# GpSimd takes over a subtraction in the neighbour stage of a four-layer graph network

**Trace summary.** The page is one execution under the profiler, slowest core; times in us unless marked ns, Lnnn a source line. Parts: engine busy times, 40 slices in busy tenths (PEclk is TensorE's granted clock), DMA queues, the critical chain, the costliest instruction groups (busy, mean ns, idle before and its releaser), DMA issues. The chain is left out here.

```text
span 22535.4 us, 707661 instructions
## 1 busy us (share of the span) xinstructions
PE 19611.4 (87%) x195280; PEld 9429.7 (42%) x195280; DVE 16696.7 (74%) x32974; ACT 18875.7 (84%) x34148; POOL 14542.6 (65%) x14546
## 2 busy tenths in 40 slices
PE   4499999999999999999999999999997777766844
PEld 1344443444434444344444444344443444446714
DVE  1488887888878888788888888788885666674182
ACT  1499999999999999999999999999996777553342
POOL 1288887888878888788877888788885555400000
PEclk6799999999999999999999999999998777788967
DMA  6611112111121111211122111211111111312433
GB/s 174 217 61 61 61 61 83 61 61 62 61 82 62 61 61 61 83 61 61 61 77 67 61 61 62 83 61 62 61 61 58 64 64 64 102 67 100 149 130 112
DMA packets 902473, 1761.41 MB, mean 78 GB/s; under 512 B 182713, under 2 KB 642176, under 8 KB 868960
## 3 DMA queue, kind: packets, MB, share of 16 engines
q1 hardware_dynamic: 898487, 1714.23, 23.9%
q0 software_dynamic: 3744, 44.28, 0.6%
HBM read 1545.38 MB, written 212.41 MB: 78 GB/s over the span
## 5 line engine op out<-in xcount | busy, mean ns | idle before, releaser
L940 POOL TENSOR_TENSOR a_probs_t<-a_probs_t,a_adj_f 128x512 f32<-128x512 f32 (+2 forms) x9216 | 12435.1, 1376 | 2740.9 <-ACT a_probs_t L1129 2695.3
L1077 DVE CUSTOM_DVE_ANT_1 a_unused<-a_score,a_adj 128x832 bf16<-128x832 f32 x12288 | 12024.5, 1020 | 2629.0 <-PE a_score L970 2608.4
L1137 ACT ACTIVATE a_probs_t<-a_probs_t 128x512 f32<-128x512 f32 (+2 forms) x9984 | 7542.9, 798 | 0.4 <-POOL a_probs_t L940 0.3
L992 PE MATMUL a_turn<-a_q,a_k 64*128 64x512 f32 (+1 forms) x19968 | 6338.2, 463 | 252.9 <-DMA a_q<-q_planes 82.9
L970 PE MATMUL a_score<-a_k_max,a_q_max 64*128 64x416 f32 x24576 | 5796.8, 399 | 251.6 <-DMA a_q_max<-q_planes 146.1
L1129 ACT ACTIVATE a_probs_t<-a_turn 128x512 f32<-128x512 f32 (+2 forms) x9216 | 5855.4, 690 | 42.0 <-PE a_turn L992 22.4
L1021 PE MATMUL a_acc<-a_probs_t,a_v 128*9 128x256 f32 x79872 | 5631.9, 381 | 2.5 <-ACT a_probs_t L1137 1.6
L1122 ACT ACTIVATE a_probs_t<-a_turn 128x512 f32<-128x512 f32 (+1 forms) x6912 | 4759.8, 703 | 229.7 <-PE a_turn L1003 202.5
L992 PEld LDWEIGHTS a_turn<-a_q,a_k 64*128 64x128 f32 (+1 forms) x19968 | 2807.5, 184 | 3450.1 <-issue 1092.3
L970 PEld LDWEIGHTS a_score<-a_k_max,a_q_max 64*128 64x128 f32 x24576 | 2472.1, 185 | 1692.5 <-issue 847.7
L1003 PE MATMUL a_turn<-a_adj_t,a_thrice_b 128*32 128x512 bf16 x30720 | 2796.9, 389 | 42.2 <-DMA a_adj_t<-a_adj_split 42.2
(11 more groups left out here) (277 smaller groups left out, 12316.8 us busy)
## 6 DMA issues: line engine op xcount, KB each, us to landing
a_k_max<-k_planes SPq DMA_DIRECT2D x1536, 208.0 KB
a_k<-k_planes SPq DMA_DIRECT2D x1536, 208.0 KB
a_v<-v_tiles SPq DMA_DIRECT2D x768, 117.0 KB
hop_rows_in<-in_adj_dram SPq DMA_DIRECT2D x50, 1663.5 KB
b_k_max<-k_planes SPq DMA_DIRECT2D x256, 208.0 KB
b_k<-k_planes SPq DMA_DIRECT2D x256, 208.0 KB
a_q_max<-q_planes SPq DMA_DIRECT2D x1536, 32.0 KB
a_q_max<-q_planes SPq DMA_DIRECT2D x3072, 16.0 KB
```

Of the source, the lines that this page charges most:

```text
L940: pool.tensor_tensor(ring_of(tiles), ring_of(tiles), adj_of(tiles), ALU.add).then_inc(added_pool, 1)
L992: mm = pe.matmul(turn[0:n, SLOTS.index(("Q", w)) % TURNS, 0:CROWS], k_op[p][rows, i * 128:i * 128 + n], q_op[p][rows, :], start=True, stop ...
L1077: dve.tensor_tensor_reduce(out=unused[0:ROWS, k % 2], in0=score[k % 2][0:ROWS, :, 0:PIECE], in1=adj_rows[0:ROWS, j].rearrange("q (s n) -> ...
L1137: act.activation(ring_of(tiles), ring_of(tiles), ACT.Exp, scale=2.0).then_inc(raised, 1)
```

**Old kernel.**

| | before |
|---|---|
| median time (3 runs) | 22528.26 us |
| the profiled execution, its time | 22537.06 us |
| its span | 22535.4 us |
| mean granted TensorE clock | 0.922 |
| first and last start of a distance pass (line 1951) | 21504.8 and 22045.7 us |
| end of the first replacement (line 1969, tile 0) | 21536.5 us |
| end of the sum of tile 23 (line 1976) | 22042.0 us |
| first start of the next stage (line 1826) | 22183.34 us |
| GpSimd, two inputs, 128x512 float32 (line 940) | 1285 ns |

**Task.**

```python
sq = jnp.sum(z * z, axis=-1)
d2 = sq[:, None] + sq[None, :] - 2.0 * (z @ z.T)
d2 = jnp.maximum(d2, 0.0)
S = jnp.sqrt(d2 + 1e-10)
S = jnp.exp(-S / (2.0 * sigma))          # sigma = 1
order = jnp.argsort(-S, axis=-1)
ranks = jnp.argsort(order, axis=-1)
S = jnp.where(ranks < k, S, 0.0)         # k = 4
A2 = S + A
out = _lap_mul(A2, x) @ W2 + b2
```

**Patch.**

`near` (the distances) gets three buffers in place of two, and `others` (the row with the kept ones replaced) two in place of one. The subtraction moves from VectorE to GpSimd, with its operands and its result in `others`. GpSimd does it for tile t-2 in turn t, after its copy for tile t. VectorE's turn is now the distances of tile t, the sum of tile t-2, and the maximum and the replacement of tile t-1. The loops are unrolled by six instead of two.

```diff
--- before.py
+++ after.py
@@ -1849,8 +1849,8 @@
 
         adj_in = sb("s_adj_in", [128, 2, N])
         squares = sb("s_squares", [128, 2, N])
-        near = sb("s_near", [128, 2, N + TOP - KEEP])
-        others = sb("s_others", [128, N + TOP - KEEP])
+        near = sb("s_near", [128, 3, N + TOP - KEEP])
+        others = sb("s_others", [128, 2, N + TOP - KEEP])
         top = sb("s_top", [128, 2, TOP])
         own_t = sb("s_own_t", [128, 2, 128])
         own_square = sb("s_own_square", [128, 2, 1])
@@ -1862,8 +1862,19 @@
         dotted, subtracted, clamped = sem("s_dotted"), sem("s_subtracted"), sem("s_clamped")
         rooted, near_ready, stepped = sem("s_rooted"), sem("s_near_ready"), sem("s_stepped")
         ends_made, kept, graph_ready = sem("s_ends_made"), sem("s_kept"), sem("s_graph_ready")
-        passed_dve, passed_pool = sem("s_passed_dve"), sem("s_passed_pool")
+        passed_dve, passed_pool, summed = sem("s_passed_dve"), sem("s_passed_pool"), sem("s_summed")
         block = ctx.enter_context(nc.Block())
+
+        def tiles_by_three(eng, body, end=RT):
+
+            sixes = (RT - 4) // 6
+            for t in range(2):
+                body(t, t % 2, t % 3)
+            with eng.Fori(0, sixes) as six:
+                for j in range(2, 8):
+                    body(six * 6 + j, j % 2, j % 3)
+            for t in range(6 * sixes + 2, end):
+                body(t, t % 2, t % 3)
 
         @block.sync
         def _(sp):
@@ -1884,14 +1895,25 @@
 
         @block.gpsimd
         def _(pool):
-            def body(t, p):
+            def leave_kept(t, p, r):
+
                 n = width(t)
+                pool.wait_ge(stepped, t * 3 + 3)
+                pool.sem_inc(passed_pool, 1)
+                pool.tensor_tensor(others[0:n, p, 0:N], near[0:n, r, 0:N], others[0:n, p, 0:N], ALU.subtract) \
+                    .then_inc(kept, 1)
+
+            def body(t, p, r):
+                if not isinstance(t, int) or t < RT:
+                    n = width(t)
+                    if after(t, 2):
+                        pool.wait_ge(dotted, t * NP - NP)
+                        pool.sem_inc(passed_pool, 1)
+                    pool.tensor_copy(own_t[:, p, 0:n], gram.xt[:, node_rows(t)]).then_inc(own_ready, 1)
                 if after(t, 2):
-                    pool.wait_ge(dotted, t * NP - NP)
-                    pool.sem_inc(passed_pool, 1)
-                pool.tensor_copy(own_t[:, p, 0:n], gram.xt[:, node_rows(t)]).then_inc(own_ready, 1)
-
-            tiles(pool, body)
+                    leave_kept(t - 2, p, (r + 1) % 3)
+
+            tiles_by_three(pool, body, end=RT + 2)
 
         @block.tensor
         def _(pe):
@@ -1919,74 +1941,79 @@
                 act.activation(squares[0:n, p, :], gram.square_along[0:n, :], ACT.Identity,
                                bias=own_square[0:n, p]).then_inc(squares_ready, 1)
 
-            def body(t, p):
+            def body(t, p, r):
                 n = width(t)
                 act.wait_ge(clamped, t + 1)
-                act.activation(near[0:n, p, 0:N], near[0:n, p, 0:N], ACT.Sqrt).then_inc(rooted, 1)
+                act.activation(near[0:n, r, 0:N], near[0:n, r, 0:N], ACT.Sqrt).then_inc(rooted, 1)
                 act.wait_ge(rooted, t + 1)
-                act.activation(near[0:n, p, 0:N], near[0:n, p, 0:N], ACT.Exp, scale=-0.5) \
+                act.activation(near[0:n, r, 0:N], near[0:n, r, 0:N], ACT.Exp, scale=-0.5) \
                     .then_inc(near_ready, 1)
                 if not isinstance(t, int) or t < RT - 1:
                     add_squares(t + 1, 1 - p)
 
             add_squares(0, 0)
-            tiles(act, body)
+            tiles_by_three(act, body)
 
         @block.vector
         def _(dve):
-            for p in range(2):
-                dve.memset(near[:, p, N:], -1.0).then_inc(ends_made, 1)
-            dve.wait_ge(ends_made, 2)
+            for r in range(3):
+                dve.memset(near[:, r, N:], -1.0).then_inc(ends_made, 1)
+            dve.wait_ge(ends_made, 3)
 
             def take_square(t, p):
                 dve.tensor_copy(own_square[0:width(t), p], column_of(gram.square, t)).then_inc(square_ready, 1)
 
-            def distances(t, p):
+            def distances(t, p, r):
                 n = width(t)
                 dve.wait_ge(squares_ready, t + 1)
+                if after(t, 3):
+                    dve.wait_ge(kept, t - 2)
+                    dve.sem_inc(passed_dve, 1)
                 if not isinstance(t, int) or t < RT - 1:
                     take_square(t + 1, 1 - p)
                 for b, (a, w) in enumerate(pieces):
                     dve.wait_ge(dotted, t * NP + (b + 1))
-                    dve.scalar_tensor_tensor(out=near[0:n, p, a:a + w], in0=dots[0:n, b % 6, 0:w], scalar=-2.0,
+                    dve.scalar_tensor_tensor(out=near[0:n, r, a:a + w], in0=dots[0:n, b % 6, 0:w], scalar=-2.0,
                                              in1=squares[0:n, p, a:a + w], op0=ALU.mult, op1=ALU.add) \
                         .then_inc(subtracted, 1)
                 dve.wait_ge(subtracted, t * NP + NP)
-                dve.tensor_scalar(near[0:n, p, 0:N], near[0:n, p, 0:N], 0.0, 1e-10, ALU.max, ALU.add) \
+                dve.tensor_scalar(near[0:n, r, 0:N], near[0:n, r, 0:N], 0.0, 1e-10, ALU.max, ALU.add) \
                     .then_inc(clamped, 1)
 
-            def keep(t, p):
-                n, base = width(t), t * 5
+            def find_kept(t, p, r):
+                n, base = width(t), t * 3
                 dve.wait_ge(near_ready, t + 1)
                 dve.sem_inc(passed_dve, 1)
-                dve.max(top[0:n, p, :], near[0:n, p, 0:N]).then_inc(stepped, 1)
+                dve.max(top[0:n, p, :], near[0:n, r, 0:N]).then_inc(stepped, 1)
                 dve.wait_ge(stepped, base + 1)
 
                 dve.sem_inc(passed_dve, 1)
                 dve.memset(top[0:n, p, KEEP:], -1.0).then_inc(stepped, 1)
                 dve.wait_ge(stepped, base + 2)
                 dve.sem_inc(passed_dve, 1)
-                dve.match_replace(others[0:n, :], top[0:n, p, :], near[0:n, p, :], 0.0).then_inc(stepped, 1)
-                dve.wait_ge(stepped, base + 3)
-                dve.tensor_tensor(near[0:n, p, 0:N], near[0:n, p, 0:N], others[0:n, 0:N], ALU.subtract) \
-                    .then_inc(stepped, 1)
+                dve.match_replace(others[0:n, p, :], top[0:n, p, :], near[0:n, r, :], 0.0).then_inc(stepped, 1)
+
+            def add_kept(t, p):
+                n = width(t)
                 dve.wait_ge(loaded[p], count(t, p))
-                dve.wait_ge(stepped, base + 4)
+                dve.wait_ge(kept, t + 1)
                 dve.sem_inc(passed_dve, 1)
-                dve.tensor_tensor_reduce(out=adj_in[0:n, p, :], in0=near[0:n, p, 0:N], in1=adj_in[0:n, p, :],
+                dve.tensor_tensor_reduce(out=adj_in[0:n, p, :], in0=others[0:n, p, 0:N], in1=adj_in[0:n, p, :],
                                          scale=1.0, scalar=0.0, op0=ALU.add, op1=ALU.add,
                                          accum_out=own_sum[0:n, p]).then_inc(graph_ready, 1)
                 dve.wait_ge(graph_ready, t + 1)
-                dve.tensor_copy(column_of(row_sums, t), own_sum[0:n, p]).then_inc(stepped, 1)
-
-            def body(t, p):
+                dve.tensor_copy(column_of(row_sums, t), own_sum[0:n, p]).then_inc(summed, 1)
+
+            def body(t, p, r):
                 if not isinstance(t, int) or t < RT:
-                    distances(t, p)
-                if after(t, 1):
-                    keep(t - 1, 1 - p)
+                    distances(t, p, r)
+                if after(t, 2):
+                    add_kept(t - 2, p)
+                if after(t, 1) and (not isinstance(t, int) or t <= RT):
+                    find_kept(t - 1, 1 - p, (r + 2) % 3)
 
             take_square(0, 0)
-            tiles(dve, body, end=RT + 1)
+            tiles_by_three(dve, body, end=RT + 2)
 
 
 def store_output(nc, sem, x_rows, out):
```

**After the run.** The kernel needs nearly the same time, 0.15% less.

The changed kernel takes 22496.03 us (22486.15 to 22511.19, 22 runs) against 22528.42 us for the kernel before (22 runs): 32.4 us less, a ratio of 0.9985 with a 95% interval of 0.9979 to 0.9991. The two profiled executions show the same inside the stage. From GpSimd's first copy to the first activation of the next stage it lasted 683.34 us before (21501.30 to 22184.64) and 653.56 us after (21504.60 to 22158.16), 29.8 us less.

A forecast was written before the change was run, and what follows sets the result against it. VectorE, held by GpSimd's subtraction, was to bound the neighbour stage: 7.5 + 1.9 (clamp) + 3.8 (sum, copies) + 7.7 (maximum, replacement) = 20.9 us a tile, a gain of about 12 us; forecast 22515 us, between 22485 and 22540.

The forecast's parts named there:

- VectorE sets the pace: Neighbour stage: a tile takes VectorE about 21.65 us, and ScalarE, TensorE and GpSimd wait for it.
- the end follows the sum of tile 23: Stage end: the last tile's load waits for the sum of tile 23, which ended at 22042.0 before the change.
- The later place of the sum: Neighbour stage: tile 23's sum now comes after the distances of tile 25, and was forecast to end at 22030.4.
- The gain is less than the 3.62 us a tile: VectorE's turn: the sum would wait for GpSimd's 7.3 us subtraction, with only distances and clamp in between; period 20.9 us.
- The clamp is held until GpSimd is done: VectorE's clamp: reading in both lanes, it takes turns with GpSimd at a read path, so its 1.9 us follow the subtraction.
- a fast clamp beside GpSimd: Alternative for VectorE's clamp: it runs beside GpSimd; period 19.0 us, gain 57 us, time 22471 us; no separate chance given.
- the length of GpSimd's subtraction: GpSimd's moved subtraction: 2.15 ns an element, which makes 7.3 us for 3327 elements.
- The 6.7 us that the prediction gave as the lower end: GpSimd's subtraction: if it takes 6.7 us, the gain is up to 26 us instead of about 12.
- The way to slower: VectorE's small copy or first distance pass is held too: period 25 us, time 22615 us; chance of slower 0.10.

**Why the prediction was right in its outcome and short in its size.**

**What came out.** 22515 us was forecast, a gain of 12 to 13 us, most likely within 0.2%. The gain is 32.4 us, 0.14%: inside the stated range and within 0.2%, but more than twice the number.

**The main cause.** VectorE gets rid of 3.62 us a tile, but now loses most of it again waiting for GpSimd, whose subtraction takes almost twice as long (6.07 or 7.2 us) and holds VectorE's clamp until it ends. The measured tiles say it in three steps: 21.65 us before; 21.06 us with the new order, buffers and loop but the subtraction still on VectorE; 17.39 us with GpSimd subtracting only half of each row, so that VectorE never waits for it; 20.13 us with the whole subtraction on GpSimd.

**VectorE sets the pace, and the end follows the sum of tile 23: right.** Before the change VectorE was busy for 477 of 511 us of the stage (21504 to 22015). The last load still runs from its issue to the last sum in 66.0 us (66.1 before), and the stage's 29.8 us are the 29.7 us by which the sum of tile 23 ended earlier (511.0 us after the start of the stage against 540.7).

**The later place of the sum costs something once: right.** The first sum comes 44.3 us into the stage instead of 39.0, a loss of 5.3 us. It is repaid by 1.52 us a tile (21.65 to 20.13), 35.0 us over 23 tiles.

**The gain is less than the 3.62 us a tile, because GpSimd takes longer than the work that VectorE has in between: right, and it is the main cause of how small the gain is.** With GpSimd subtracting only half of each row and all else as changed, the kernel was 89.6 us faster than before in place of 32.4. The 57 us between them (63.3 us between the two stages in the traces, 653.56 and 590.22 us) are what waiting for the whole subtraction costs.

**The clamp is held until GpSimd is done: right.** The clamp, which takes 1.89 us alone, was on record for 5.12 us where the subtraction took 7.20 us, and for 3.99 us where it took 6.08; each time it ended about 1.75 us after it. With the clamp written as a pass with one input from SBUF and one from PSUM, 3.62 us alone, it was not held: it took 3.62 us beside the subtraction, a tile took 19.1 to 19.2 us whether GpSimd's subtraction was short or long, and the kernel was 47.7 us faster than before. With a clamp at half the speed the kernel's gain was 15 us larger. The intervals of the two gains overlap (27 to 70 us and 20 to 47 us), but the stages in the traces, 635.8 us against 653.6, say the same. The alternative that the prediction priced, a fast clamp beside GpSimd, with a gain of 57 us, did not come. The Trainium skill, "SBUF — State Buffer", section "Who interferes with whom", states both sides, that a VectorE operation in a 2-port mode and GpSimd block each other for the whole instruction, and that one with at most one SBUF input outside these modes does not contend. The clamps at 5.12 and 3.62 us agree.

**The step that failed: the length of GpSimd's subtraction.** The prediction took 7.3 us for every tile, from 2.15 ns an element in other stages, which gave 20.9 us a tile. That nearly holds for 14 of the 26 tiles (7.2 us, and 20.74 us from one turn's first distance pass to the next, 21722.06 to 21742.80). The other 12 took 6.07 us, and their turns 19.6 us. The mean tile was 20.13 us, and 23 x (20.9 - 20.13) = 17.7 us is nearly the whole of the miss in the end of the sum of tile 23 (529.1 us into the stage forecast, 511.0 measured). Of these 17.7 us, 23 x (20.74 - 20.13) = 14.0 us come from the short subtractions, and 3.7 us from a turn that was forecast 0.16 us too long even with the long one: above all, the sum starts 1.68 us after GpSimd's end where the prediction put the clamp's full 1.9 us. With only the addresses changed so that, by the sizes in the kernel, each row of `near` (the distances) begins 12 bytes past a multiple of 64 and each row of `others` (the subtraction's other input and its output) at one, all 26 took 6.08 us, and the kernel was 45.7 us faster than before. The 6.7 us that the prediction gave as the lower end, for a gain of 26 us, is close to the mean of the 26 (6.68 us).

**A part of the gain has nothing to do with GpSimd, which the prediction did not say.** With the subtraction put back on VectorE and the rest left as changed, the stage in the trace was 9.0 us shorter than before (a tile 21.06 us in place of 21.65). The kernel's time, 9.4 us lower with a ratio of 0.9987 to 1.0006, agrees but doesn't prove it. Of the 0.59 us a tile, 0.19 are a wait between the subtraction and the sum and 0.17 an idle spell at the end of the loop's body in every second tile, both of which are gone; the rest stays open. So order, buffers and unrolling make the stage 9.0 us shorter, and moving the subtraction as well makes it another 20.8 us shorter (674.35 to 653.56). This is no part of the miss above, as the prediction added up the turn in its new order.

**The way to slower did not occur.** VectorE's small copy and the distance passes were not held: the passes took 4.00 us beside the subtraction, as without it.

**What to carry to other kernels.**

Work that moves to GpSimd is worth what VectorE can do meanwhile without waiting for its result and without being held by its instruction. So list the passes in between and mark the fast ones: the clamp, at 0.57 ns an element (1.89 us for 3327), was held until GpSimd's instruction had ended. A held pass is on record as busy, so compare its duration with what it takes alone. Here a clamp at half speed, with its other operand in PSUM, was the better one next to GpSimd. The sum, which reads two SBUF tensors, needed GpSimd's result anyway, so no run here shows whether such a pass would be held. And take GpSimd's duration from the buffers at hand, row by row, before trusting a mean: it can alternate with their addresses.

**What the runs showed of the hardware.**

- GpSimd's two-input float32 subtraction of 3327 elements took 6.07 us or 7.2 us (1.82 or 2.16 ns an element), by the addresses of its operands. A row of either buffer is 13324 bytes long, 12 more than a multiple of 64. If both buffers begin alike modulo 64 bytes, which no run here shows, it was short in the changed kernel where the start of `near` lay 12 or 24 bytes above that of `others` (modulo 64), and long where both were alike or `near` lay 12 bytes below. With 1664 elements it had two durations as well, 3.13 and about 3.7 us. Which distance matters, and whether the output's address has a part in it, was not tried.
- GpSimd is held as well: its copy of 128 columns, 0.29 us alone, took 1.95 us behind the held clamp and about 0.29 us beside the clamp with an operand in PSUM.
- The sum of two SBUF tensors took 3.70 us where that copy overlapped its start (copy until 21731.37, sum from 21731.15) and 3.62 us where it did not.
